# Attention and a quantised FFN on one core: the causal mask and the rotated halves of q and k move to other engines

## What was changed

The exponentials of a unit's diagonal blocks were masked by an extra matmul that added a large negative number before the exponential; now GpSimd sets them to zero after it (a new step `cut`). The halves of q and k for the rotation were exchanged by a VectorE shuffle within each head's 32 rows; now the rows of a tile of four heads are interleaved (row d*4 + j is element d of head j), so that the exchange is that of partitions 0 to 63 with 64 to 127, and ScalarE writes them exchanged as it leaves PSUM. Weights, biases and rope tables of q and k are laid out to match. The TURN list is a new one with the step `rot` gone and `cut` in it; its entries are not shown here.

```diff
+def columns(m, raw, *parts):
+    if m >= 2:
+        return [(raw, *parts)]
+    raw = raw.rearrange("p c (o j d) -> p (c o) j d", j=HG, d=D)
+    parts = [part.rearrange("p c (o d j) -> p (c o) d j", j=HG, d=D) for part in parts]
+    return [(raw[:, :, j], *(part[:, :, :, j] for part in parts)) for j in range(HG)]
...
-                    act.activation(W[m][:, 0], aw[m % 2][:], ACT.Copy, scale=W_UP).then_inc(s_ahi, 1)
+                    for raw_part, part in columns(m, aw[m % 2][:], W[m][:, 0]):
+                        act.activation(part, raw_part, ACT.Copy, scale=W_UP).then_inc(s_ahi, 1)
...
+                    for j in range(HG):
+                        for dst, src in ((b_q, biases[0]), (b_k, biases[1])):
+                            sp.dma_start(dst[j:P:HG, :], src[j * D:(j + 1) * D, :]).then_inc(s_w, 16)
...
-                                             qkp[j * D:(j + 1) * D, 0 if role == "hi" else 1, src:src + 2, :]
+                                             qkp[j:P:HG, 0 if role == "hi" else 1, src:src + 2, :]
...
# GpSimd
-                        after(pool, s_rot, "rot", t, i)
-                        pool.tensor_tensor(rot[:, i % 2], rot[:, i % 2], sin[:], ALU.mult).then_inc(s_mul, 1)
+                        after(pool, s_rot, "take", t, i)
+                        pool.tensor_tensor(rot[:, (8 * t + i) % 2], rot[:, (8 * t + i) % 2], sin[:], ALU.mult).then_inc(s_mul, 1)
+                    elif kind == "cut":
+                        g, e = arg
+                        u = EXP_UNITS[e]
+                        starts = [col for _, _, col in heads_blocks(u // 5, True)[u % 5]]
+                        step = (starts + [P])[1]
+                        flat = pt[:].rearrange("p u c -> p (u c)")[:, u * S:u * S + len(starts) * step]
+                        diagonal = flat.rearrange("p (k c) -> p k c", c=step)[:, :, 0:P] if step > P else flat
+                        after(pool, s_exp, "ex", t, g, e)
+                        pool.affine_select(out=diagonal, in_=diagonal, compare_op=ALU.is_ge, fill=0.0, base=0,
+                                           pattern=[[0, 2]] * (len(starts) - 1) + [[1, P]], channel_multiplier=-1).then_inc(s_cut, 1)
...
# ScalarE, step "take"
                         after(act, s_full, "qk", t, i)
+                        after(act, s_sum, "sum", *back(t, i, 2, 8))
+                        for half in range(2):
+                            there, here = (slice(h * P // 2, (h + 1) * P // 2) for h in (half, 1 - half))
+                            act.activation(rot[there, (8 * t + i) % 2], bank_of("qk", t, i)[here, :], ACT.Identity,
+                                           bias=bias[here, eo:eo + 1], scale=PROJ_DOWN * QK_UP).then_inc(s_rot, 1)
                         after(act, s_lo, "low", *back(t, i, 4, 8))
                         act.activation(tmp[:, i % 4], bank_of("qk", t, i)[:], ACT.Identity, bias=bias[:, eo:eo + 1],
...
# VectorE
-                    elif kind == "rot":
...
-                        dve.stream_shuffle(rot[:, i % 2], tmp[:, i % 4],
-                                           [(d + D // 2) % D for d in range(D)]).then_inc(s_rot, 1)
...
# TensorE, step "exp"
-                            pe.matmul(bank[:, col:col + w], ks[0:MROWS, at_ring, j, tb * P:(tb + 1) * P],
-                                      qs[0:MROWS, at_ring, j, tb * P:S], start=True, stop=False)
-                            last = pe.matmul(bank[:, col:col + P], identb[:], mask_t[:],
-                                             start=False, stop=True)
+                            last = pe.matmul(bank[:, col:col + w], ks[0:MROWS, at_ring, j, tb * P:(tb + 1) * P],
+                                             qs[0:MROWS, at_ring, j, tb * P:S], start=True, stop=True)
...
# TensorE, step "pv"
-                        after(pe, s_exp, "ex", t, g, PV_AFTER[part])
+                        after(pe, s_cut, "cut", t, g, PV_AFTER[part])
```

More of the change, by code:

```diff
@@ L72, in wait @@
             eng.sem_inc(past, 1)
+SPLIT_AT = (0, HG, 2 * HG, 2 * HG + 1, 2 * HG + 2)
+def columns(m, raw, *parts):
[4 more added lines that the diff above has]
+    return [(raw[:, :, j], *(part[:, :, :, j] for part in parts)) for j in range(HG)]
 def weight_stage(nc, wf, attn_w, wf_parts, W):
@@ L120, in _ @@
                     if m >= 2:
-                        sp.wait_ge(s_alo, m - 1)
+                        sp.wait_ge(s_alo, SPLIT_AT[m - 1])
                     sp.dma_start(aw[k][:], attn_w[m]).then_inc(s_ain[k], 16)
@@ L163, in _ @@
                 for m in range(4):
-                    dve.wait_ge(s_ahi, m + 1)
-                    dve.scalar_tensor_tensor(W[m][:, 1], aw[m % 2][:], W_UP, W[m][:, 0],
-                                             ALU.mult, ALU.subtract).then_inc(s_alo, 1)
+                    for k, (raw_part, part, low) in enumerate(columns(m, aw[m % 2][:], W[m][:, 0], W[m][:, 1])):
+                        dve.wait_ge(s_ahi, SPLIT_AT[m] + k + 1)
+                        dve.scalar_tensor_tensor(low, raw_part, W_UP, part, ALU.mult, ALU.subtract).then_inc(s_alo, 1)
                 def quantise(k, n):
@@ L249 @@
 TURN = (
[L250 to L254, removed]
@@ L255 @@
-    ("max", 0, 1, 2), ("pv_take", -1, 2), ("rows_take", 0, 0), ("max", 0, 1, 3), ("c_low", 1), ("out", -2, 3),
-    ("scores", 0, 1, 4), ("x", 1, 2), ("exp", -1, 3, 6), ("exp", -1, 3, 7), ("x_high", 1, 2), ("scores", 0, 1, 5),
-    ("add", -2, 3), ("max", 0, 1, 4), ("max", 0, 1, 5), ("ex", -1, 3, 6), ("x_low", 1, 2), ("xn2_store", -2, 0),
[3 rows of a table removed]
-    ("max", 0, 1, 6), ("load_x", 2), ("exp", 0, 0, 0), ("rstd2", -2, 3), ("x_low", 1, 3), ("max", 0, 1, 7),
[3 rows of a table removed]
-    ("exp", 0, 0, 4), ("scores", 0, 1, 9), ("max", 0, 1, 9), ("take", 1, 1), ("ex", 0, 0, 4), ("mp", 0, 1),
@@ L266 @@
[L266 to L305, removed]
+    ("scores", -2, 3, 6), ("take", -1, 6), ("qk", -1, 7), ("max", -2, 3, 6), ("exp", -2, 2, 1), ("ex", -2, 2, 0),
@@ new lines @@
+    ("cut", -2, 1, 8), ("scores", -2, 3, 7), ("stack", -1, 1), ("ex", -2, 2, 1), ("scores", -2, 3, 8),
+    ("high", -1, 4), ("sum", -1, 5), ("v", -1, 1), ("high", -1, 5), ("exp", -2, 2, 2), ("take", -1, 7),
+    ("max", -2, 3, 7), ("exp", -2, 2, 3), ("low", -1, 4), ("scores", -2, 3, 9), ("bias", -3, 1), ("ex", -2, 2, 2),
+    ("max", -2, 3, 8), ("v_take", -1, 1), ("low", -1, 5), ("cut", -2, 2, 0), ("ex", -2, 2, 3), ("ao_low", -3, 1),
+    ("max", -2, 3, 9), ("mp", -2, 3), ("scores", -1, 0, 0), ("pv", -2, 1, 1), ("scores", -1, 0, 1),
@@ new lines @@
+    ("exp", -2, 2, 4), ("ao_high", -3, 3), ("mul", -1, 6), ("ex", -2, 2, 4), ("exp", -2, 2, 5), ("cut", -2, 2, 1),
+    ("ao_low", -3, 2), ("cut", -2, 2, 2), ("cut", -2, 1, 9), ("ao_low", -3, 3), ("cut", -2, 2, 3), ("pv", -2, 1, 2),
+    ("cut", -2, 2, 4), ("rows", -2, 3), ("sum", -1, 6), ("max", -1, 0, 0), ("ex", -2, 2, 5), ("rows_take", -2, 3),
+    ("exp", -2, 2, 6), ("exp", -2, 2, 7), ("out", -3, 0), ("max", -1, 0, 1), ("add", -3, 0), ("ex", -2, 2, 6),
+    ("scores", -1, 0, 2), ("mul", -1, 7), ("v", -1, 2), ("ex", -2, 2, 7), ("scores", -1, 0, 3), ("high", -1, 6),
@@ new lines @@
+    ("max", -1, 0, 2), ("scores", -1, 0, 4), ("stack", -1, 2), ("out", -3, 1), ("sum", -1, 7), ("v_take", -1, 2),
+    ("pv_take", -2, 1), ("x", 0, 0), ("max", -1, 0, 3), ("max", -1, 0, 4), ("x_high", 0, 0), ("exp", -2, 2, 8),
+    ("exp", -2, 2, 9), ("place", -2, 3), ("ex", -2, 2, 8), ("scores", -1, 0, 5), ("add", -3, 1), ("max", -1, 0, 5),
+    ("high", -1, 7), ("pv", -2, 2, 0), ("rstd2", -3, 0), ("x_low", 0, 0), ("x1_store", -3, 0), ("exp", -2, 3, 0),
+    ("ex", -2, 2, 9), ("nrm2", -3, 0), ("low", -1, 6), ("resid", -3, 2), ("cut", -2, 2, 5), ("scores", -1, 0, 6),
@@ new lines @@
+    ("rstd2", -3, 1), ("ex", -2, 3, 0), ("scores", -1, 0, 7), ("exp", -2, 3, 1), ("ex", -2, 3, 1), ("max", -1, 0, 6),
+    ("max", -1, 0, 7), ("cut", -2, 3, 0), ("cut", -2, 3, 1), ("v", -1, 3), ("nrm2", -3, 1), ("cut", -2, 2, 6),
+    ("scores", -1, 0, 8), ("xn2", -3, 0), ("top2", -3, 0), ("scores", -1, 0, 9), ("v_take", -1, 3), ("low", -1, 7),
+    ("xn2_take", -3, 0), ("out", -3, 2), ("x1_store", -3, 1), ("cut", -2, 2, 7), ("exp", -2, 3, 2),
+    ("max", -1, 0, 8), ("exp", -2, 3, 3), ("cut", -2, 2, 8), ("x", 0, 1), ("max", -1, 0, 9), ("ex", -2, 3, 2),
@@ new lines @@
+    ("bias", -3, 2), ("x_high", 0, 1), ("top2", -3, 1), ("scores", -1, 1, 0), ("cut", -2, 2, 9), ("pv", -2, 2, 1),
+    ("mp", -1, 0), ("add", -3, 2), ("max", -1, 1, 0), ("exp", -2, 3, 4), ("scores", -1, 1, 1), ("c_high", 0),
+    ("x_low", 0, 1), ("ex", -2, 3, 3), ("scores", -1, 1, 2), ("stack", -1, 3), ("cut", -2, 3, 2), ("ex", -2, 3, 4),
+    ("max", -1, 1, 1), ("pv", -2, 2, 2), ("scores", -1, 1, 3), ("max", -1, 1, 2), ("pv_take", -2, 2),
+    ("max", -1, 1, 3), ("rows", -1, 0), ("xn2", -3, 1), ("scores", -1, 1, 4), ("cut", -2, 3, 3), ("resid", -3, 3),
@@ new lines @@
+    ("exp", -2, 3, 5), ("exp", -2, 3, 6), ("scores", -1, 1, 5), ("cut", -2, 3, 4), ("rows_take", -1, 0),
```

(75 more changed lines are left out.)

## The program it belongs to

```python
# x, ctx: (8, 512, 512); 16 heads of 32
def xattn(query, key, value, Wq, bq, Wk, bk, Wv, bv, Wo, bo):
    q, k, v = proj(query, Wq, bq), proj(key, Wk, bk), proj(value, Wv, bv)
    q = q * cos + rotate_half(q) * sin          # rotate_half: [-x2, x1]
    k = k * cos + rotate_half(k) * sin
    scores = einsum('bhsd,bhtd->bhst', q, k) / sqrt(32)
    scores = where(causal, -inf, scores)
    out = einsum('bhst,bhtd->bhsd', softmax(scores), v)
    return out.transpose(0, 2, 1, 3).reshape(B, S, E) @ Wo.T + bo
x = x + xattn(layernorm(x), ctx, ctx, ...)
x = x + ffn(layernorm(x))     # 4-bit weights, 16-bit activations, three 512x1536 products
```

## Where the time went without the edit

| what | value |
|---|---|
| time, median of 3 runs | 1726.16 us (1724.85 to 1726.25) |
| profiled execution | 1725.05 us, its span 1723.0 us |
| PE busy | 1499.1 us (87%) |
| DVE busy | 1266.0 us (73%) |
| ACT busy | 904.8 us (53%) |
| POOL busy | 213.4 us (12%) |

### Profiler output for the unedited kernel

The page is one execution under the profiler, slowest core; times in us unless marked ns, Lnnn a source line. Parts: engine busy times, 40 slices in busy tenths (PEclk is TensorE's granted clock), DMA queues, the critical chain, the costliest instruction groups (busy, mean ns, idle before and its releaser), DMA issues.

```text
span 1723.0 us, 24280 instructions
## 1 busy us (share of the span) xinstructions
PE 1499.1 (87%) x9104; PEld 718.1 (42%) x9104; DVE 1266.0 (73%) x2329; ACT 904.8 (53%) x1186; POOL 213.4 (12%) x287
## 2 busy tenths in 40 slices
PE   1389999999999999996499999999999700999997
PEld 1134445454545454443144444444444300444443
DVE  6497999999999998885255555389998988444341
ACT  2244555656565655453133333299979987534340
POOL 0232023232323231312100000000000000000000
PEclk9999999999999999998699999999999955999999
DMA  5422323233332332212545453467762489254442
GB/s 183 152 81 69 91 78 98 80 98 92 90 104 88 105 109 55 89 60 84 228 186 205 170 211 150 153 251 293 288 238 104 181 312 364 86 198 150 153 171 92
DMA packets 99525, 257.98 MB, mean 150 GB/s; under 512 B 13392, under 2 KB 38224, under 8 KB 95952
## 3 DMA queue, kind: packets, MB, share of 16 engines
q1 hardware_dynamic: 99408, 256.44, 42.5%
HBM read 142.87 MB, written 88.08 MB: 134 GB/s over the span
## 4 chain that ended last, share of the span: by engine, by line
PE 35%; issue 8%; ACT 5%; DMA 2%; DVE 1%; POOL 0%; SPq 0%; POOLq 0%; ACTq 0%; DVEq 0%
PE f_bank L895 20%; PE f_bank L1521 14%; ACT f_gq L1176 2%; DMA f_raw<-scratch_g_raw 1%; ACT f_stage L1158 1%; ACT f_size L1183 1%; PE f_bank L1487 1%; DMA f_res<-scratch_x 0%; ACT f_sig L1169 0%; DVE f_res L1461 0%; DVE f_gq L1386 0%; DVE f_oi L1444 0%; ACT f_xp L1143 0%; DVE f_peak_u L1329 0%; DVE f_xi L1294 0%
## 5 line engine op out<-in xcount | busy, mean ns | idle before, releaser
L1521 PE MATMUL f_bank<-f_w_up_down,f_op 128*128 128x512 f16 x1152 | 251.3, 382 | 95.0 <-DVE f_op L1454 95.0
L895 PE MATMUL f_bank<-f_xp,f_w_gate 128*128 128x512 f16 x1152 | 253.1, 381 | 20.3 <-DVE f_xp L1298 20.3
L675 DVE CUSTOM_DVE_ANT_0 a_sc<-a_sc,a_causal 128x512 f32<-128x512 f32 (+3 forms) x512 | 239.6, 514 | 41.2 <-PE a_sc L782 39.5
L895 PE MATMUL f_bank<-f_xp,f_w_up_down 128*128 128x512 f16 x1152 | 249.7, 379 | 4.5 <-ACT f_stage L1158 4.5
L599 ACT ACTIVATE a_pt<-a_sct 128x512 f32<-128x512 f32 x320 | 179.8, 592 | 113.2 <-PE a_sct L806 112.6
L1521 PEld LDWEIGHTS f_bank<-f_w_up_down,f_op 128*128 128x128 f16 x1152 | 113.2, 98 | 233.1 <-issue 98.8
L1158 ACT ACTIVATE f_stage<-f_bank 128x512 f32<-128x512 f32 x192 | 107.2, 592 | 179.0 <-PE f_bank L895 174.9
L895 PEld LDWEIGHTS f_bank<-f_xp,f_w_gate 128*128 128x128 f16 x1152 | 113.2, 98 | 155.4 <-issue 23.7
L895 PEld LDWEIGHTS f_bank<-f_xp,f_w_up_down 128*128 128x128 f16 x1152 | 112.3, 98 | 141.7 <-ACT f_stage L1158 5.5
L1329 DVE TENSOR_REDUCE f_peak_g<-f_stage 128x1 f32<-128x1536 f32 x32 | 56.1, 1752 | 111.0 <-ACT f_stage L1158 111.0
L532 POOL TENSOR_TENSOR a_rot<-a_rot,a_sin 128x512 f32<-128x512 f32 x64 | 91.2, 1432 | 364.5 <-DVE a_rot L653 364.5
(11 more groups left out here) (160 smaller groups left out, 2263.9 us busy)
## 6 DMA issues: line engine op xcount, KB each, us to landing
f_u<-scratch_u_raw SPq DMA_DIRECT2D x62, 768.0 KB, 6.2
scratch_g_raw<-f_stage SPq DMA_DIRECT2D x32, 768.0 KB, 3.3
f_raw<-scratch_g_raw SPq DMA_DIRECT2D x32, 768.0 KB, 4.6
scratch_u_raw<-f_stage SPq DMA_DIRECT2D x32, 768.0 KB, 3.7
a_ks<-a_qkp SPq DMA_DIRECT2D x192, 64.0 KB, 2.0
a_qs<-a_qkp SPq DMA_DIRECT2D x192, 64.0 KB, 2.0
a_xt<-in_x SPq DMA_DIRECT2D x8, 1024.0 KB, 5.9
a_ct<-in_ctxT SPq DMA_DIRECT2D x8, 1024.0 KB, 6.1
```

Of the source, the lines that this page charges most:

```text
L675: last = dve.tensor_tensor_reduce(bank[:, col:col + w], bank[:, col:col + w], causal[:, S - w:], 1.0, LOWEST, ALU.add, ALU.max, accum_out= ...
L895: last = pe.matmul(bank, left(a, c), right(z, c), start=n == 0, stop=n == 3 * chunks - 1)
L1521: last = pe.matmul(bank[:, (i * ST + st) % 8].rearrange("p (r n) -> p r n", r=C), op[:, c, a, j, cols], w_down[:, rows_of, z, ic % C, :], ...
```

## On the chip

Run time went down by 1.0%.

The changed kernel takes 1706.49 us (median; 1705.42 to 1706.78) against 1725.51 us of the kernel before beside it (1723.31 to 1726.25): 19.0 us less. The ratio is 0.9897, with a 95% interval of 0.9885 to 0.9909, which is 16 to 20 us. The profiled execution of the changed kernel has a span of 1705.0 us.

What follows compares the result with a forecast made beforehand. The prediction took TensorE to bound attention. 31 us less for masks, 2 us more on the path and 3 us lost to waits made 26 us less, about 1700 us, between 1688 and 1722.

Steps and rivals of the forecast that it cites:

- Main cause: Attention stage: TensorE sets the pace, busy 299.71 of 300 us, so work taken off it shortens the stage.
- The largest term, 31 us for the masks: Attention on TensorE: 512 mask matmuls removed, each holding the engine 0.06 us between starts, about 31 us less.
- 3 us of waits: Attention: 3 us lost to waits at the seams of the turns.
- the start's 2 us: On the path: extra hop before the product with v, plus small loads and strided writes at the start, about 2 us.
- the PSUM bank of a q or k tile freed later: ScalarE's added half-tile evacuations free a q or k tile's PSUM bank some 1.4 us later; no cost in the sum.
- VectorE falls further behind TensorE: Attention: 64 shuffles at 752 ns leave VectorE, 48 us, so it does not catch TensorE as the limit.
- Selects and extra evacuations off the path: Attention: GpSimd's selects (110 to 220 us) and ScalarE's 128 evacuations (88 us) stay off the path, if order gives slack.
- The prediction's way to slower: Attention: GpSimd and VectorE slow each other, products with v wait for selects, 48 us given back: 1743 us; slower, chance 0.14.

## Afterwards

### Why the prediction was right, and what it mis-sized

Forecast was 1700 us, 26 us less (1688 to 1722); measured 1706.49, 19.0 us less (17.8 by the ratio, by which the runs below are compared).

**Main cause, right.** The kernel got faster because the 512 mask matmuls left TensorE, which set the pace of attention (299.71 of 300 us busy). Taking out the masks alone from the kernel before gave 18.3 us; moving only them to GpSimd, with the shuffles left on VectorE and the old order, gave 17 us; putting them back into the changed kernel cost 23 us and left it 5 us slower than the kernel before. The rest of the change, the exchange by ScalarE with its layout and new order, nets nothing that these runs can tell from zero once the masks are gone: against the kernel with only the masks moved, attention took 6.6 us less and began 3.9 us later.

**The largest term, 31 us for the masks: right as TensorE's time.** The prediction took 0.06 us a mask from the step between two starts. From the start of attention to the FFN, TensorE was busy 30.1 us less in the changed kernel, 59 ns a mask, and 28.1 us less with the masks alone taken out. Issued once more, the 512 cost 22.6 us, 44 ns on average, and 50 ns in the turns (one a batch item) where TensorE has almost no idle time. The Trainium skill (Perfetto Trace Analysis, opening note) calls matmul busy time a bad metric for how close a kernel is to its roofline, because matmuls are pipelined; the trace agrees that records overlap: a mask's record lasted 0.22 us, and 64 more of them lengthened a full turn by 3.2 us.

**The terms that were mis-sized: 3 us of waits were 7.5, and the start's 2 us were 4.2.** Between the two traces 30.1 less 7.5 less 4.2 makes the 18.4 us. The forecast placed the waits at the seams of the turns; the traces have 2.6 us of the added idle time in the first turn, 4.0 spread over the five turns that were full, and 1.0 after those. The largest new wait is one that the prediction named without a price, the PSUM bank of a q or k tile freed later: the projections' matmuls wait 6.1 us for ScalarE's third evacuation, and did not before. At the start, splitting the q and k weights into strided pieces took 4.75 us instead of 1.91 for a matrix on ScalarE, and attention began 4.2 us later. With the host laying the columns out the kernel took 1702.34 us, 4 us less by ratio, with intervals that overlap a little.

**VectorE falls further behind TensorE: true of its load, but its relief was worth something.** VectorE went from 282.65 to 270.10 us of 300. With the masks alone gone and the shuffles still there, TensorE idled 8.0 us of 480 in mid-attention (1.2 before), nearly all of it waiting for VectorE's row maxima; taking the shuffles out as well gave another 12.6 us. With selects put behind the exponentials of the old order the same removal gave 2.6 us, within the noise. In the changed kernel the waits for the maxima are as long as before (7.8 and 8.1 us from the start of attention to the FFN). Part of the relief was given back. In the kernel before, VectorE's addition of the rotated tile, 150 to 630 us:

```profile
L661 DVE TENSOR_TENSOR a_tmp<-a_tmp,a_rot 128x512 f32<-128x512 f32 x47 | 37.3, 793 | 1.6
```

and in the changed kernel:

```profile
L689 DVE TENSOR_TENSOR a_tmp<-a_tmp,a_rot 128x512 f32<-128x512 f32 x48 | 50.6, 1055 | 1.7
```

Its mean rose from 793 to 1055 ns, because in the new order more of these additions meet a two-input operation on GpSimd (over 512 columns: 22 of 48 overlap one in the trace, 5 of 47 before). Eight a turn make 2.1 us of VectorE given back from the 6.0 us of shuffles. How much of the end that is was not isolated by a run.

**Selects and extra evacuations off the path: right for the selects in the order that came with the change, not quite for the evacuations.** No matmul of the changed kernel waits for a select, and without its selects it took 0.9922 of the time before, not less than with them (0.9897). The evacuations brought the 6.1 us of waits above; no run isolates their price. Both hang on the order: the whole change in the old one took 1833.53 us, 6.3% more than before, with ScalarE waiting 58.0 us of 480 for VectorE, TensorE's projections 40.0 us for ScalarE, and a mean granted clock of 0.94. The prediction's way to slower, products with v waiting for selects, was thus not the strongest; in these runs the extra evacuations in the old order were.

### What to carry to other kernels

A small matmul between large ones is priced by the step between starts, not by its record: here 60 ns and not 220, and TensorE's busy time fell by 59 ns a mask. That is what leaves the engine, not what leaves the kernel: with the masks alone gone the kernel gave back 18.3 us, because TensorE then waited for VectorE, and with the shuffles gone too 30.9. (The shuffles alone were not taken out, so what each relief adds to the other is not fully shown.) A step that frees a buffer later belongs in the sum with a price. An order of steps is part of a change: the same operations took 1706 us in one and 1834 us in another.
